# Segment attention in a two-layer decoder: scores in pairs on four tiles, and another order of the step

**Profiler page.** The page is one execution under the profiler, slowest core; times in us unless marked ns, Lnnn a source line. Parts: engine busy times, 40 slices in busy tenths (PEclk is TensorE's granted clock), DMA queues, the critical chain, the costliest instruction groups (busy, mean ns, idle before and its releaser), DMA issues. The chain is left out here.

```text
span 1262.8 us, 24943 instructions
## 1 busy us (share of the span) xinstructions
PE 978.9 (78%) x9375; PEld 622.7 (49%) x9377; DVE 791.7 (63%) x2011; ACT 681.3 (54%) x1437; POOL 412.0 (33%) x515
## 2 busy tenths in 40 slices
PE   4599999998378889678999993368778678792783
PEld 3477787786233444356766772123334334441343
DVE  6677777773266677267777765345557567547666
ACT  3266666666225565578778783236555546461221
POOL 0587777776332220044212125021122223101000
PEclk9599999999679999889999996658979889895976
DMA  6300000000232130121000001633423242200001
GB/s 197 36 2 2 2 2 2 2 2 1 36 51 43 29 50 3 35 67 34 2 1 1 1 1 14 68 44 39 54 39 54 41 57 41 39 4 0 1 0 33
DMA packets 53040, 35.70 MB, mean 28 GB/s; under 512 B 12679, under 2 KB 49724, under 8 KB 52924
## 3 DMA queue, kind: packets, MB, share of 16 engines
q1 hardware_dynamic: 50812, 32.59, 15.6%
q10 hardware_dynamic: 2112, 1.55, 0.4%
HBM read 11.51 MB, written 1.05 MB: 10 GB/s over the span
## 5 line engine op out<-in xcount | busy, mean ns | idle before, releaser
L1301 DVE TENSOR_REDUCE self_peak<-self_scores 128x4 f32<-128x1024 f32 (+1 forms) x96 | 116.5, 1222 | 98.1 <-PE self_scores L1352 98.0
L1210 ACT ACTIVATE self_probs<-self_scores 128x1024 f32<-128x1024 f32 x96 | 98.2, 1023 | 98.2 <-PE self_scores L1352 96.6
L620 ACT ACTIVATE seg_probs<-seg_scores,seg_neg_peak 128x80 f32<-128x80 f32 x256 | 80.4, 327 | 75.1 <-DVE seg_neg_peak L701 74.3
L1789 DVE TENSOR_TENSOR moe_h_low<-moe_h,moe_h_high 128x512 fp32r<-128x512 f32 x128 | 86.9, 687 | 50.8 <-ACT moe_h_high L1696 50.3
L565 POOL TENSOR_TENSOR seg_swapped<-seg_swapped,table 128x256 f32<-128x256 f32 x128 | 100.6, 786 | 16.3 <-DVE seg_swapped L698 16.3
L1301 DVE TENSOR_REDUCE cross_peak<-cross_scores 128x4 f32<-128x1024 f32 x64 | 77.9, 1224 | 38.6 <-PE cross_scores L1352 37.6
L1687 ACT ACTIVATE moe_h<-moe_h,b 128x512 f32<-128x512 f32 x128 | 84.4, 659 | 23.3 <-PE moe_h L1843 19.3
L1210 ACT ACTIVATE cross_probs<-cross_scores 128x1024 f32<-128x1024 f32 x64 | 65.3, 1023 | 49.5 <-PE cross_scores L1352 49.3
L1657 POOL TENSOR_TENSOR moe_acc<-moe_scaled,moe_acc 128x512 f32<-128x512 f32 x28 | 36.2, 1293 | 130.8 <-DVE moe_scaled L1801 130.7
L1696 ACT ACTIVATE moe_h_high<-moe_h 128x512 fp32r<-128x512 f32 x128 | 76.7, 599 | 4.1
L1485 PE MATMUL self_pv<-self_probs,values 128*32 128x128 f32 (+1 forms) x1024 | 67.8, 364 | 1.1 <-ACT self_o_cols L1214 1.1
(11 more groups left out here) (411 smaller groups left out, 2716.1 us busy)
## 6 DMA issues: line engine op xcount, KB each, us to landing
stack<-cross_part SPq DMA_DIRECT2D x96, 64.0 KB
self_raw<-self_part SPq DMA_DIRECT2D x96, 64.0 KB
stack<-self_part SPq DMA_DIRECT2D x96, 64.0 KB
moe_raw<-in_L_ffn_W SPq DMA_DIRECT2D x16, 256.0 KB, 2.9
stack<-in_L_attn_W_qkv SPq DMA_DIRECT2D x6, 256.0 KB, 4.8
self_v_raw<-self_vT SPq DMA_DIRECT2D x16, 64.0 KB
out<-x SPq DMA_DIRECT2D x1, 1024.0 KB, 5.1
self_y_raw<-self_oT_own SPq DMA_DIRECT2D x32, 24.0 KB
```

Of the source, the lines that this page charges most:

```text
L620: ins = act.activation(probs[:, r, i, :], scores[n % 2][:, A_KEYS * i:A_KEYS * i + A_KEYS], ACT.Exp, bias=neg_peak[:, r, i:i + 1], accum_o ...
L1210: act.activation(probs[:, u % RING, :], pairs[pair_of["exp", g, n]][:], ACT.Exp, scale=w["scale"])\
L1301: dve.reduce_max(to, heads, AX.X).then_inc(max_free, 1)
L1789: dve.tensor_tensor(h_part[1][:, S % RING, :], h_ps[S % RING][:], h_part[0][:, S % RING, :], ALU.subtract)\
```

**Old kernel.**

- median of 3 runs: 1272.78 us (1264.85 to 1274.02)
- profiled execution: 1264.68 us, span 1262.8 us
- TensorE busy, whole kernel: 978.9 us (78%)
- VectorE busy: 791.7 us (63%)
- ScalarE busy: 681.3 us (54%)
- GpSimd busy: 412.0 us (33%)
- segment attention, 40 to 309 us: 269 us: TensorE 245.8, VectorE 184.9, ScalarE 171.2, GpSimd 211.8

**Reference program.**

```python
x = x + _L0_attn_ref(_layernorm(x), g_norm, W_qkv, W_out, pm)

# _L0_attn_ref: 16 heads of 64, SEG = 64, p = 16
x = seq * rsqrt(mean(seq * seq) + eps) * g_norm
q, k, v = split(x @ W_qkv, 3)
q = q * cos + _rotate_half(q) * sin          # the same for k
q, k, v = map(seg_fold, (q, k, v))           # segments of 64 rows
k, v = concatenate((pmk, k)), concatenate((pmv, v))
scores = einsum('bhid,bhjd->bhij', q, k) * dh ** (-0.5)
scores = where((j < p) | (j - p <= i), scores, NEG_INF)
out = einsum('bhij,bhjd->bhid', softmax(scores), v) @ W_out
```

**Modification.** Scores of two units (`par` 0 and 1, the two heads of a chunk's 128 rows) are issued together: mask and scores go as 64x64 tiles that alternate over both halves of the rows and of the columns, into two of now four banks. The transposed probabilities have one bank in place of two, and the output projection takes a projection bank, not one of its own. In the order, the transposes stand first in a slot; one value projection stands in each odd slot; the last slot has no chunk, and the last two chunks stand around the first output.

```diff
 for u in range(NU):
+    body.append(("probsT", 0, u))
+    if u % 2 == 0:
+        body.append(("pair", 0, u + 2) if u + 2 < NU else ("pair", 1, u + 2 - NU))
     body.append(("scores", 0, u + 2) if u + 2 < NU else ("scores", 1, u + 2 - NU))
     if u in (3, 5, 7):
         body.append(("heads", 0, (u - 3) // 2))
-    body += mine[:1]
+    if u < NU - 1:
+        body.append(("chunk", 1, 2 * u))
     body.append(("norm", 0, u + 1) if u + 1 < NU else ("norm", 1, 0))
-    body.append(("probsT", 0, u))
-    body += mine[1:]
     if u == 1:
         body.append(("xn", 2, 0))
+    if u < NU - 1:
+        body.append(("chunk", 1, 2 * u + 1))
+    if u % 2:
+        body.append(("v", 1, u // 2))
     if u in (2, 4, 6):
         body.append(("pv", 0, u // 2 - 1))
-body += [products[at], products[at + 1], ("pv", 0, 3), ("out", 0, 0), ("heads", 0, 3)] + products[at + 2:] + [("out", 0, 1), ("xT", 2, 0)]
+body += [("pv", 0, 3), ("chunk", 1, NCH - 2), ("out", 0, 0), ("heads", 0, 3), ("chunk", 1, NCH - 1), ("out", 0, 1), ("xT", 2, 0)]
...
-scores = [pb(f"scores{i}", [128, 512]) for i in range(2)]
-pT = [pb(f"pT{i}", [A_KEYS, 512]) for i in range(2)]
+scores = [pb(f"scores{i}", [128, 512]) for i in range(4)]
+pT = pb("pT", [A_KEYS, 512])
 pv = pb("pv", [128, 512])
-y = pb("y", [128, 512])
...
-mm(bank[:, 0:4 * A_KEYS], ident_b[:], chip["seg_mask_b"][:].rearrange("p i k -> p (i k)"),
-   start=True, stop=False)
+for sg in range(2):
+    for par in range(2):
+        rows = slice(64 * par, 64 * par + 64)
+        mm(banks[par][64 * sg:64 * sg + 64, 0:4 * A_KEYS], ident_b[rows, rows], mask[rows, :],
+           start=True, stop=False)
 for i in range(4):
     for sg in range(2):
-        seg = 2 * t + sg
-        ins = mm(bank[64 * sg:64 * sg + 64, A_KEYS * i:A_KEYS * i + A_KEYS],
-                 q[r:r + 64, b, 4 * g + i, SEG * seg:SEG * seg + SEG], k[r:r + 64, b, 4 * g + i, seg, :],
-                 start=False, stop=(i == 3))
-ins.then_inc(scores_full, 1)
+        for par in range(2):
+            seg, r = 2 * t + sg, 64 * par
+            ins = mm(banks[par][64 * sg:64 * sg + 64, A_KEYS * i:A_KEYS * i + A_KEYS],
+                     q[r:r + 64, b, 4 * g + i, SEG * seg:SEG * seg + SEG], k[r:r + 64, b, 4 * g + i, seg, :],
+                     start=False, stop=(i == 3))
+ins.then_inc(scores_full, 2)
...
 for c in range(A_CHUNKS):
-    ins = mm(y[:, 0:D], oT[:, n, c, :], w_out[:, c, :], start=(c == 0), stop=(c == A_CHUNKS - 1))
-ins.then_inc(y_full, 1)
+    ins = mm(proj[bank][:, 0:D], oT[:, n, c, :], w_out[:, c, :], start=(c == 0), stop=(c == A_CHUNKS - 1))
+ins.then_inc(proj_full[bank], 1)
```

More of the change, by code:

```diff
@@ L425, in segment_attention @@
     NV = 2 * GT
-    products = [("chunk", 1, c) for c in range(NCH)] + [("v", 1, n) for n in range(NV)]
     product = ((0, 0), (0, 1), (1, 0))
-    in_slot = (2, 2, 2, 2, 2, 2, 2, 2)
-    body, at = [("ln", 2, 0)], 0
+    body = [("ln", 2, 0)]
     for u in range(NU):
-        mine, at = products[at:at + in_slot[u]], at + in_slot[u]
+        body.append(("probsT", 0, u))
+        if u % 2 == 0:
+            body.append(("pair", 0, u + 2) if u + 2 < NU else ("pair", 1, u + 2 - NU))
         body.append(("scores", 0, u + 2) if u + 2 < NU else ("scores", 1, u + 2 - NU))
@@ L434, in segment_attention @@
             body.append(("heads", 0, (u - 3) // 2))
-        body += mine[:1]
+        if u < NU - 1:
+            body.append(("chunk", 1, 2 * u))
         body.append(("norm", 0, u + 1) if u + 1 < NU else ("norm", 1, 0))
-        body.append(("probsT", 0, u))
-        body += mine[1:]
         if u == 1:
             body.append(("xn", 2, 0))
+        if u < NU - 1:
+            body.append(("chunk", 1, 2 * u + 1))
+        if u % 2:
+            body.append(("v", 1, u // 2))
         if u in (2, 4, 6):
             body.append(("pv", 0, u // 2 - 1))
-    body += [products[at], products[at + 1], ("pv", 0, 3), ("out", 0, 0), ("heads", 0, 3)] + products[at + 2:] + [("out", 0, 1), ("xT", 2, 0)]
+    body += [("pv", 0, 3), ("chunk", 1, NCH - 2), ("out", 0, 0), ("heads", 0, 3), ("chunk", 1, NCH - 1), ("out", 0, 1), ("xT", 2, 0)]
     first = [("ln", 0, 0), ("xn", 0, 0), ("ln", 1, 0), ("xT", 0, 0), ("xn", 1, 0)] + [("chunk", 0, c) for c in range(NCH // 2)]
-    first += [("scores", 0, 0), ("chunk", 0, 8), ("scores", 0, 1), ("chunk", 0, 9), ("norm", 0, 0)]
+    first += [("pair", 0, 0), ("scores", 0, 0), ("chunk", 0, 8), ("scores", 0, 1), ("chunk", 0, 9), ("norm", 0, 0)]
     first += [("chunk", 0, c) for c in range(10, NCH)] + [("v", 0, n) for n in range(NV)] + [("xT", 1, 0)]
@@ L458, in segment_attention @@
     proj_uses = []
-    run(lambda what, n, s: proj_uses.append((what, n, s)) if what in ("chunk", "v", "xT") else None)
+    run(lambda what, n, s: proj_uses.append((what, n, s)) if what in ("chunk", "v", "xT", "out") else None)
     PROJ = {use: m for m, use in enumerate(proj_uses)}
@@ L511, in segment_attention @@
         proj = [pb(f"proj{i}", [128, 512]) for i in range(2)]
-        scores = [pb(f"scores{i}", [128, 512]) for i in range(2)]
-        pT = [pb(f"pT{i}", [A_KEYS, 512]) for i in range(2)]
+        scores = [pb(f"scores{i}", [128, 512]) for i in range(4)]
+        pT = pb("pT", [A_KEYS, 512])
         pv = pb("pv", [128, 512])
-        y = pb("y", [128, 512])
-        pT_memory = y[:, 384:512]
+        pT_memory = pv[:, 384:512]
         PIECES = W_PIECES
@@ L534, in segment_attention @@
         keys_filled = sem("keys_filled")
-        y_full, y_free = sem("y_full"), sem("y_free")
         dve_chain = sem("dve_chain")
@@ L619, in do @@
                         for i in range(4):
-                            ins = act.activation(probs[:, r, i, :], scores[n % 2][:, A_KEYS * i:A_KEYS * i + A_KEYS], ACT.Exp,
+                            ins = act.activation(probs[:, r, i, :], scores[n % 4][:, A_KEYS * i:A_KEYS * i + A_KEYS], ACT.Exp,
                                                  bias=neg_peak[:, r, i:i + 1], accum_out=sums[:, r, i, :])
@@ L624, in do @@
                         act.wait_ge(pT_full, s * NU + n + 1)
-                        act.activation(probsT[:, n % RING, :], pT[n % 2][:], ACT.Copy).then_inc(pT_free, 1)
+                        act.activation(probsT[:, n % RING, :], pT[:], ACT.Copy).then_inc(pT_free, 1)
                     elif what == "heads":
@@ L700, in do @@
                         dve.wait_ge(scores_full, s * NU + n + 1)
-                        dve.reduce_max(neg_peak[:, n % RING, :], scores[n % 2][:, 0:4 * A_KEYS].rearrange("p (h k) -> p h k", h=4),
+                        dve.reduce_max(neg_peak[:, n % RING, :], scores[n % 4][:, 0:4 * A_KEYS].rearrange("p (h k) -> p h k", h=4),
                                        AX.X, negate=True).then_inc(peak_ready, 1)
@@ L710, in do @@
                     elif what == "out":
-                        dve.wait_ge(y_full, s * GT + n + 1)
+                        bank, times = proj_filled(what, n, s)
+                        dve.wait_ge(proj_full[bank], times)
                         row = x[:, s * GT + n, :]
-                        dve.tensor_tensor(row, row, y[:, 0:D], ALU.add).then_inc(y_free, 1)
+                        dve.tensor_tensor(row, row, proj[bank][:, 0:D], ALU.add).then_inc(proj_free[bank], 1)
                 run(do)
@@ L763, in do @@
                         ins.then_inc(proj_full[bank], 1)
-                    elif what == "scores":
-                        g, t, par = units[n]
-                        bank, r = scores[n % 2], 64 * par
+                    elif what == "pair":
+                        g, t, _ = units[n]
+                        banks = [scores[(n + par) % 4] for par in range(2)]
                         pe.wait_ge(term_used, s * NCH + (g + 1) * NCH // 2)
@@ L769, in do @@
                             pe.wait_ge(memory_ready, 1)
-                        if s * NU + n >= 2:
-                            pe.wait_ge(scores_free, s * NU + n - 1)
-                        mm(bank[:, 0:4 * A_KEYS], ident_b[:], chip["seg_mask_b"][:].rearrange("p i k -> p (i k)"),
-                           start=True, stop=False)
+                        if s * NU + n >= 4:
+                            pe.wait_ge(scores_free, s * NU + n - 2)
+                        mask = chip["seg_mask_b"][:].rearrange("p i k -> p (i k)")
@@ L782, in do @@
                     elif what == "probsT":
-                        if s * NU + n >= 2:
-                            pe.wait_ge(pT_free, s * NU + n - 1)
+                        if s * NU + n >= 1:
+                            pe.wait_ge(pT_free, s * NU + n)
                         pe.wait_ge(probs_ready, s * NU + n + 1)
                         for i in range(4):
-                            ins = nc.tensor.transpose(pT[n % 2][:, 128 * i:128 * i + 128], probs[:, n % RING, i, :], ident)
+                            ins = nc.tensor.transpose(pT[:, 128 * i:128 * i + 128], probs[:, n % RING, i, :], ident)
@@ L810, in do @@
                             pe.wait_ge(w_out_in, 16)
```

(8 more changed lines are left out.)

**Outcome.** Run time went up by 1.5%.

The changed kernel took 1286.28 us in the median of four runs (1283.13 to 1293.36), against 1271.49 us before (1264.85 to 1274.02, four runs too). The ratio is 1.0154 with a 95% interval of 1.0113 to 1.0195: slower, where faster was forecast. The profiled execution took 1288.56 us, its span 1286.6 us against 1262.8 before. All of it lies in the segment attention: its last output projection ends at 316.95 us before (the row of 40 to 309 us further up stops short of it) and at 342.51 us after.

The account below looks back on a forecast made before the run. TensorE and VectorE were taken to fill the eight slots, TensorE alone the tail. Less score work and a shorter tail, partly lost to stalls, gave steps of 29.5 us, 2.4 less, 19 over eight: 1254 us, range 1237 to 1271.

Parts of the forecast that it names:

- the way to the other side: Segment attention: ScalarE's copies hold projection banks, each slot pair grows 0.9 us; step 33 us, kernel 1281; slower given 0.13.
- Paired scores: Segment attention slots: pair 1.2 to 1.4 us against 1.9; 2 to 2.8 us less TensorE work a step, partly hidden.
- The tail: After the eight slots: value projections move to odd slots, two short projections come in; about 6.2 us, 2.3 less.
- full clock: Segment attention steps: TensorE was taken as nearly always busy, at full clock.

**Why the prediction was wrong.**

The prediction was 1254 us, faster by 1.4%; the kernel took 1286.28 us and was slower by 1.5%.

A step (one batch) has eight slots with one unit of scores each, and behind them a tail with the last value product and the two output projections. "Two slots" are measured from one of VectorE's row maxima to the second one after it, at the same place in a step.

**The main cause.** The transposes at the head of each slot are what made the kernel slower. With the transposes alone put back between the chunks, the changed kernel took 1272.08 us, and with everything else of the order put back as well 1268.66 us; with the transposes alone put first in that last kernel, it took 1301.72 us. The kernel before took 1268 to 1269 us beside them; with the transposes put back, the rest of the new order still left a ratio of 1.0048 (1.0011 to 1.0086). The transposes of a slot need VectorE's division, which VectorE does late in the slot before. TensorE works its list in order, so with the transposes at the head it can't start the scores and the two chunks that stand behind them; VectorE then runs out of scores. In the trace TensorE waits up to 1.6 us for divisions, VectorE waits 0.98 us for scores about twice in a step, and two slots take 6.87 us where they took 5.70. With the transposes between the chunks, scores and the first chunk are already under way when the division ends, and this wait isn't in the traces.

**Part of it is how long the division takes.** With the transposes at the head, TensorE waits for the division, and so its length goes into the slots. With the transposes alone put first, two slots took 6.53 us in steps where their two divisions took 0.82 and 0.49 us, and 6.86 us in steps of the same execution where they took 1.06 and 0.57. In the changed kernel they took 1.06 and 0.57 us too, and two slots 6.87. So about 0.3 of the 1.17 us goes with the longer divisions. With pairs in the order of before, a division of 1.05 us left two slots at 5.70.

**The step that failed.** The prediction counted what the new order takes out of the tail and puts into the slots, and took the length of the slots from the engines' busy times; that the transposes moved to the head of the slot it didn't cost at all. It named one source of stalls, ScalarE's value copies holding the projection banks, and gave it 0.9 us for two slots and 1281 us as the way to the other side. The size was near (1.17 us, 1286 us), the engine was the wrong one: ScalarE waited for TensorE's transposes, 19.9 us in 130 us. With the value projections taken out of the odd slots, two slots still took 6.53 us, with short divisions; with them in and the transposes put back, 5.92 us. The transposes account for the kernel's being slower; that it then took 1272.08 and not 1254 us has the two reasons that follow.

**Paired scores: the price was too high, the worth far too high.** A pair was put at 1.2 to 1.4 us of TensorE, since loads and issue were not to halve; it took 0.81 us, against 1.9 us for two units, and the 32 weight loads of a pair took 0.69 us, where the 16 of one unit took 0.61. Some 2 us a step were to come from it, less what VectorE hides. All of it is hidden: with pairs and new banks in the order of before, the ratio was 1.0005 (0.9966 to 1.0045), and two slots took 5.70 us to the hundredth as before and the first six 16.87 against 16.89, while TensorE's busy time in a step fell from 30.9 to 27.4 us. In the two slots VectorE was busy for 5.39 and GpSimd for 5.46 of 5.70 us; which of the two sets them isn't shown. That TensorE was busy for 97% of a step before didn't mean that it set the pace. The Trainium skill, TensorEngine Tiling (Array Packing), section PSUM Bottleneck, states that tiling speeds up TensorE but not PSUM evacuation, which may become the bottleneck after a fourfold speedup. The trace agrees in part: 3.5 us less TensorE work left the same 5.70 us, with VectorE, which reads the scores out of PSUM, nearly full; but in these two slots GpSimd was as full.

**The tail: the work was right, a wait was missed.** The tail was to be 6.2 us. From the start of its value product to the next batch's transposes it was 5.8 us (171.89 to 177.70), but TensorE stood for 1.7 us ahead of it. The value product needs the PSUM bank that ScalarE empties with the copy of the heads, and that copy stands behind four exponentials; the value projections that filled this time before were gone. With that copy put ahead of the exponentials the wait was 0.47 us, yet a step lost only 0.3 us, because the output then waited for another copy. So with this wait the tail gained 1.0 us where 2.3 were forecast: 7.50 us from the end of the last slot's work to the next batch's transposes (170.20 to 177.70), against 8.46 (157.86 to 166.32). Together with the rest of the new order it is nearly a draw: a step of 32.2 us with the transposes put back and all else new, 32.0 us with pairs alone. In the former the first six slots took 18.63 us and in the latter 16.87, so what the tail gives the slots take back; that the value projections cost this there is likely, but no run takes them out of that kernel alone.

**The clock.** Three steps of the profiled execution took 38.4, 35.6 and 37.2 us in place of 34.1, together 8.9 us of the 25.6 us by which the segment attention grew. They had a lower granted clock (0.87, 0.95 and 0.91); none of the steps before had. (The first step is 0.8 us longer than the others in the kernel before too.) Pairs in the order of before had none either, and every kernel with a part of the new order had at least one. The prediction reckoned with full clock.

**What to carry to other kernels.**

Ask of every instruction that is moved ahead in an in-order list what it waits for, and what stands behind it: work that waits for the slowest engine's last result belongs behind work that feeds that engine. Cheaper work on an engine that looks busy is worth only what the idle time of the others shows; where VectorE and GpSimd have next to none, count nothing. An instruction that a loop waits for makes the loop longer when another engine holds it up. When work is taken out of a tail, look which wait it was filling.

**What the runs showed of the hardware that was not expected.**

With four 64x64 tiles in use instead of two, a score product took about half the time: 32 records of a pair in 0.72 us, where 16 records of one unit took 0.77 us, and the four mask products began only 0.16 us ahead of the scores in place of 0.24.

The granted clock fell after a stand in the tail, in some steps and not in others. These rows (bounds in us; then the length, PE, PEld, DVE, ACT and POOL busy, and the granted clock) show the tail of a step of 35.6 us and that of a step of 34.1 us in the kernel after:

```profile
136.00:138.00 2.00, 1.74 (x32) 1.63 (x32) 0.00 (x0) 1.27 (x3) 0.00 (x0) 0.62 0.00 0
138.00:140.00 2.00, 2.00 (x11) 2.00 (x10) 0.79 (x3) 0.60 (x1) 0.01 (x1) 0.52 0.00 0
140.00:142.00 2.00, 1.88 (x17) 1.71 (x16) 0.54 (x2) 0.00 (x0) 1.45 (x2) 1.00 0.00 0
...
172.00:174.00 2.00, 2.00 (x41) 1.93 (x42) 0.30 (x1) 1.50 (x3) 0.00 (x0) 1.00 0.00 0
```

TensorE stood for 1.69 us ahead of both. Behind the first stand the clock was near its lower level of 1.2 GHz for some 3 us, and the value product took 1.82 us in place of 1.15; behind the second it stayed at 2.4 GHz. So a stand of this length alone doesn't decide it. Nor does a shorter stand keep the clock up. With ScalarE's copy of the last heads put ahead of the exponentials, TensorE stood for 0.47 us ahead of the value product and for 0.70 us ahead of the first output, and in one step of that trace this output took 3.53 us in place of 2.02, at a granted clock of 0.50:

```profile
232.97 3.53 PE L826 MATMUL seg_proj<-seg_w_out,seg_oT 128*128 128x128 f32 x16 [0.70 <-ACT seg_v L619]
```

```profile
234.00:236.00 2.00, 2.00 (x11) 2.00 (x11) 0.00 (x0) 0.00 (x0) 0.73 (x1) 0.50 0.00 0
```

What decides it stays open.

VectorE's division took 0.49 to 1.07 us in the changed kernel. It took 1.06 when it began at 160.79, just behind a GpSimd multiplication of 0.73 us that began at 160.78; and when the division began first, at 147.09, it took 0.49 and the GpSimd multiplication from 147.14 took 1.03. The Trainium skill, SBUF — State Buffer, section Who interferes with whom, says that a VectorE instruction with two SBUF inputs contends with a GpSimd instruction that reads SBUF, and that the order of issue decides who is held up; these two places agree. What this costs depends on the order: with the transposes first, 0.32 us more of division went with 0.33 us more for two slots (6.53 to 6.86), while with pairs in the order of before a division of 1.05 us lay in two slots of 5.70 us that were no longer for it.
